# A two-layer graph network: beta moves from GpSimd to ScalarE's copy, slot tables are built by scans, the barrier between stages goes

## The chip, the cores and the metric

One core of a Trainium2 chip. The time is the device time of one execution in microseconds. The kernel before takes 3563.77 us, the median of 3 runs (3560.34 to 3568.41).

## The reference, cut to what matters

```python
# N = 50000 nodes, E = 12500 edges sorted by dst, width 128
h = relu(layernorm(x))
msg = relu(concat(h[src], edge_attr) @ W_msg + b_msg)
mean_msg = segment_sum(msg, dst) / max(counts, 1)          # counts: edges of each dst
y = concat(h, mean_msg) @ W_upd + b_upd
x1 = x + relu(layernorm(y) * gamma + beta + h)
h = relu(layernorm(x1)) @ Wemb
for l in range(3):                                          # 8 heads
    attn = segment softmax of clip(K[src] . Q[dst]) over V[src]
    h = layernorm(h + attn @ Wo[l] + bo[l]) * g1 + b1ln
    h = layernorm(h + relu(h @ W1[l] + b1) @ W2[l] + b2) * g2 + c2
return x1 + h
```

## The kernel before

**Tiles.** A tile is 512 rows of 128 columns, held as 128 partitions with 4 rows each. There are 98 node tiles and 25 slot tiles (chunks). A chunk c is 512 edges sorted by destination; its slot tile holds, for each edge place, the destination's row, updated with the running sum of the messages. The last place of a destination holds the true result, and it is written over the node's row at the very end.

**Three stages.** (1) *Sort* (0 to about 215 us): one-hot matmuls rank the edges, indirect DMAs put them in order. (2) *Update* (about 221 to 1191 us): 123 tiles, of `u_order`: 12 node tiles, then three node tiles and one slot tile for each chunk, then the rest of the node tiles. (3) *Layers* (from 1194 us): 3 layers of 123 tiles each, then the scatter of the last rows.

**Order.** Every engine runs a loop `for v in range(U_STEPS + U_DRAIN)` (136 steps) whose body calls its operations with fixed offsets; offset k means that tile v - k is treated. Nothing but semaphores joins the engines, and each engine takes its instructions in the order written. In step v of the update stage:
- VectorE: `statistics_y(v-5)` (batch statistics of the projected tile, from PSUM), `scales_of(v-1)` (reciprocal L1429, then the shift `x_sh` L1431, of what ScalarE's square root gave), `join(v-6)` (L1466 adds `x_based`, L1472 makes `x_out`, then its statistics), for chunks `message_statistics(v)`, `count_edges(v-1)` (a scan, L1495), `normalise_message(v-2)`, `invert_counts(v-4)`, `sum_messages(v-5)` (a scan, L1527), `average(v-8)`; then `scale_y(v-5)` (L1456), `statistics_x(v)`, `scales_of(v-7, "3")`.
- ScalarE: `keep_h(v-11)`, `keep_x(v-3)` (copies the transposed tile from PSUM to `x_T`, L1106), three square roots (L1076), `keep_message`, `normalise_x(v-2)`, `normalise_x1(v-8)`, `message_value`, `keep_x1(v-9)`.
- TensorE: `turn_x(v-3)`, `turn_message(v-3)`, `project_update(v-4)` (the bias row as a float32 matmul of 128x512 with the identity, L871, then the weights), `project_message(v-4)`, `embed(v-10)` (bias L897, then weights L899; PSUM banks 4 and 7 in turn), `turn_x1(v-9)` (L911).
- GpSimd: `add_beta(v-3)` (L682, `x_based = x_norm + beta`, 128x512 from SBUF to SBUF), eight indirect gathers of edge rows and four of node rows for each chunk, spread over steps, and `resolve` (L693): two lookups per step of the node-to-place map, 200 in all, which give `src_place` and `dst_place`.
- SyncE: loads of `x_in`, per chunk four small DMAs that take the edge counts through DRAM to a table of shares (L426, L434, L441, L450), and the stores of `x_out` and `h_out`.

**Chunk rhythm.** A chunk begins every 4 steps, from v = 10 to v = 106 (`m_begun`). A step's length is thus a mean over 4 steps; the program's pattern repeats after 4.

**Around it.** At step 6 VectorE builds `same` (L1398): for each of 12800 edge places whether the place before has the same destination, from `dst_sorted`, a table that one DMA writes to all 128 partitions (L479). All layer weights are loaded by SyncE ahead of the update loop (L485 to L490). Between update and layers stands a barrier: SyncE waits for every store and raises `stored` (L503), for which TensorE, ScalarE, VectorE and GpSimd wait; then TensorE folds biases through the weights (30 small matmuls, L929) and VectorE writes `folded` (L1565), and the first `load_rows` (L514) is issued.

**Layers.** In step v of a layer GpSimd does `rescale(v-7)` (L742, L747: two 128x512 operations) and then `gather_rows` for a chunk that begins 4 steps later (L731); TensorE's `turn_edges` (L946) needs these rows. In the last layer VectorE also adds `x1` (L1718).

## Time and profile before

| | us |
|---|---|
| median of 3 runs | 3563.77 |
| profiled execution | 3561.34 |
| its span, first to last instruction | 3559.6 |
| sort, until the first statistics of x | 221.1 |
| first and last store of `x_out` | 278.7 and 1178.3 |
| first load of a layer | 1193.8 |

The profiled execution is 1.74 us longer than its span and 2.43 us below the median. Busy times are those of the page; a step of the update stage is read from the stores of `x_out`, one per step, and a chunk's rhythm from the stores of its counts, one per 4 steps. A row of the windows has the stretch, its length, the busy us (and count) of PE, PEld, DVE, ACT and POOL, the granted clock of TensorE, the busy share of the DMA engines and GB/s. A row of the timeline has start, length, engine and line, and in brackets the idle time ahead of it and what ended it. A row of a group has busy us and mean ns, then the idle time. A row of waits has us in total, times, and the longest.

### The profile page before, as it was taken

What the parts mean: (1) busy time and instruction counts of PE and PEld (TensorE: products, weight loads), DVE (VectorE), ACT (ScalarE), POOL (GpSimd) and SP (SyncE); (2) the same over time, 40 slices, a digit from 0 to 9 for tenths busy, and PEclk for the clock granted to TensorE, in tenths of its full rate; (3) what the DMA queues carried; (4) which work ended last, traced back from release to release, by engine and by line L of the source; (5) the groups of instructions that cost most, each with busy time, mean ns of one, the idle gap of its engine ahead of it and who ended that gap; (6) DMA issues with size and microseconds to landing.
All of it is one profiled execution on the core that took longest, in us unless ns stands there. A gap on an engine that the chain in (4) does not pass through costs nothing.

```text
span 3559.6 us, 62755 instructions
## 1 busy us (share of the span) xinstructions
PE 3034.6 (85%) x16611; PEld 2173.9 (61%) x16611; DVE 2884.0 (81%) x7971; ACT 2552.3 (72%) x5795; POOL 2521.2 (71%) x2181
## 2 busy tenths in 40 slices
PE   7946778778778899999999999999998999999930
PEld 2324555555556667777777677777776666766620
DVE  8848999999998568888887788888888999999930
ACT  1536777777778778888888788888887777777720
POOL 2647888888861277887875878778757777878566
PEclk9978999999999999999999999999999999999965
DMA  2043444444443333333333333333335544545432
GB/s 83 1 139 102 129 127 125 130 128 129 131 125 109 116 105 113 107 114 112 106 109 111 116 106 114 113 106 115 107 111 154 145 145 142 152 143 151 134 105 80
DMA packets 276780, 417.48 MB, mean 117 GB/s; under 512 B 93923, under 2 KB 99059, under 8 KB 276197
## 3 DMA queue, kind: packets, MB, share of 16 engines
q1 hardware_dynamic: 234852, 349.17, 31.5%
q0 software_dynamic: 41600, 64.54, 7.2%
q8 instruction: 133, 2.18, 0.3%
q14 instruction: 195, 1.59, 0.1%
HBM read 244.12 MB, written 170.76 MB: 117 GB/s over the span
## 4 chain that ended last, share of the span: by engine, by line
DVE 26%; PE 26%; issue 16%; POOL 13%; ACT 8%; DMA 7%; SPq 3%; DVEq 0%; POOLq 0%; ACTq 0%
PE ps L1014 8%; DVE x_bn L319 6%; POOL n_out L747 4%; POOL n_scaled L742 3%; PE ps L1029 3%; PE ps L1028 3%; DVE x_sum L1456 3%; DVE n_norm L1707 3%; PE ps L991 2%; DMA dst_rows<-h_tab,dst_place 2%; DVE n_bn L319 2%; DVE x_out L1472 2%; DVE x_sum L1466 2%; POOL src_rows L731 2%; SPq L573 2%
## 5 line engine op out<-in xcount | busy, mean ns | idle before, releaser
L742 POOL TENSOR_TENSOR n_scaled<-n_norm,g_rows 128x512 f32<-128x512 f32 x369 | 481.2, 1304 | 352.6 <-DVE n_norm L1707 349.2
L1014 PE MATMUL ps<-n_T,w 128*128 128x512 f32 x1476 | 701.9, 598 | 11.3 <-ACT n_relu L1253 11.1
L1230 ACT ACTIVATE n_norm<-n_in,n_sh,n_rs 128x128 f32<-128x128 f32 x1476 | 604.0, 482 | 0.0
L747 POOL TENSOR_TENSOR n_out<-n_scaled,c_rows 128x512 f32<-128x512 f32 x369 | 530.7, 1438 | 102.0 <-POOL n_scaled L742 102.0
L1028 PE MATMUL ps<-w,n_relu 128*128 128x128 f32 x2952 | 570.8, 275 | 0.0
L1029 PE MATMUL ps<-w,n_relu 128*128 128x128 f32 x2952 | 570.7, 275 | 0.0
L1253 ACT ACTIVATE n_relu<-ps,folded 128x512 f32<-128x512 f32 x738 | 462.1, 678 | 94.8 <-PE ps L1014 93.4
L1707 DVE TENSOR_SCALAR n_norm<-ps,n_bn,n_rs 128x128 f32<-128x128 f32 x1476 | 504.0, 403 | 13.5
L1028 PEld LDWEIGHTS ps<-w,n_relu 128*128 128x128 f32 x2952 | 445.8, 191 | 106.4 <-issue 106.4
L1014 PEld LDWEIGHTS ps<-n_T,w 128*128 128x128 f32 x1476 | 270.5, 192 | 313.2 <-issue 312.5
L1029 PEld LDWEIGHTS ps<-w,n_relu 128*128 128x128 f32 x2952 | 448.2, 192 | 0.0
L319 DVE BATCH_NORM_STATS2 n_bn<-ps 128x6 f32<-128x256 f32 x738 | 279.0, 419 | 173.2 <-PE ps L1029 171.9
L1027 PE MATMUL ps<-ident,n_T 128*128 128x128 f32 x1476 | 402.3, 273 | 0.0
L731 POOL DMA_INDIRECT dst_rows<-h_tab,dst_place x300 | 319.0, 1063 | 97.5 <-issue 88.0
L731 POOL DMA_INDIRECT src_rows<-h_tab,src_place x300 | 326.1, 1087 | 45.1 <-issue 16.5
L1218 ACT ACTIVATE n_sd<-n_bn,eps 128x4 f32<-128x4 f32 x369 | 109.1, 296 | 315.8 <-DVE n_bn L319 315.7
L1242 ACT ACTIVATE n_T<-ps,folded,vec_cols 128x512 f32<-128x512 f32 x369 | 280.2, 759 | 2.2 <-PE ps L1003 2.1
L871 PE MATMUL ps<-b_wide,ident 128*128 128x512 f32 x246 | 148.9, 690 | 144.3 <-DVE x_sum L1456 134.4
L319 DVE BATCH_NORM_STATS2 n_bn<-n_in 128x6 f32<-128x256 f32 x738 | 271.2, 408 | 0.1
L1027 PEld LDWEIGHTS ps<-ident,n_T 128*128 128x128 f32 x1476 | 210.5, 143 | 88.3 <-issue 88.3
L682 POOL TENSOR_TENSOR x_based<-x_norm,beta_row 128x512 f32<-128x512 f32 x123 | 157.4, 1279 | 147.9 <-ACT x_norm L1095 146.2
L1076 ACT ACTIVATE x_sd<-x_bn,eps 128x4 f32<-128x4 f32 x369 | 84.2, 289 | 238.3 <-DVE x_bn L319 238.2
(186 smaller groups left out, 6887.6 us busy)
## 6 DMA issues: line engine op xcount, KB each, us to landing
n_in<-h_tab SPq DMA_DIRECT2D x294, 256.0 KB, 2.8
h_tab<-n_out SPq DMA_DIRECT2D x246, 256.0 KB, 3.2
x_tab<-x_out SPq DMA_DIRECT2D x123, 256.0 KB, 3.7
h_tab<-h_out SPq DMA_DIRECT2D x123, 256.0 KB, 3.1
n_add<-x_tab SPq DMA_DIRECT2D x123, 256.0 KB, 2.9
x_in<-in_x SPq DMA_DIRECT2D x97, 256.0 KB, 2.7
out<-n_out SPq DMA_DIRECT2D x97, 256.0 KB, 2.8
e_rinv<-inv_tab SPq DMA_DIRECT2D x600, 32.0 KB
```

What stands on the lines that cost most here:

```text
L319: ins = dve.bn_stats(out[:, j:j + 2, :].rearrange("p j k -> p (j k)"), rows[:, j:j + 2, :].rearrange("p j f -> p f j"))
L731: pool.indirect_dma_start(out=rows[:, j, :], out_offset=None, in_=tabs[l][:, :], in_offset=bass.IndirectOffsetOnAxis(ap=at, axis=0)).then_ ...
L742: pool.tensor_tensor(out=n_scaled[q][:, :, :], in0=n_norm2[q][:, :, :], in1=wide(g2_rows[:, l, :]), op=ALU.mult).then_inc(f["scaled"], 1)
L747: ins = pool.tensor_tensor(out=n_out[q][:, :, :], in0=n_scaled[q][:, :, :], in1=wide(c_rows[:, l, :]), op=ALU.add)
L1014: mm = pe.matmul(bank(1 + k), w1[:, l, k * P:(k + 1) * P], n_T[r % 4][:, :], start=True, stop=True)
L1027: pe.matmul(o, n_T[r % 4][:, c], ident[:, :], start=True, stop=False, is_transpose=True)
L1028: pe.matmul(o, n_relu[r % 4][:, 0, c], w2[:, l, 0, :], start=False, stop=False)
L1029: mm = pe.matmul(o, n_relu[r % 4][:, 1, c], w2[:, l, 1, :], start=False, stop=True)
L1230: ins = act.activation(n_norm[r % 4][:, j, :], n_in[r % 8][:, j, :], ACT.Identity, bias=n_sh[q][:, j:j + 1], scale=n_rs[q][:, j:j + 1])
L1242: act.activation(n_T[r % 4][:, :], bank(0), ACT.Identity, bias=folded[:, l, 5:6], scale=vec_cols[:, g:g + 1]).then_inc(f["turned_copy"], 1)
L1253: ins = act.activation(n_relu[r % 4][:, k, :], bank(1 + k), ACT.Relu, bias=folded[:, l, 3 + k:4 + k])
L1707: ins = dve.tensor_scalar(n_norm2[q][:, j, :], blocks(3 + r % 2)[:, j, :], n_mv2[q][:, j, 0:1], n_rs2[q][:, j:j + 1], ALU.subtract, ALU.mult)
```

## The change

1. **Beta.** `add_beta` and its ring `x_based` go. ScalarE's `keep_x` becomes an Identity activation with beta as a bias per partition, so `x_T` holds h + beta, transposed. TensorE's new `turn_back(v-5)` transposes it back into PSUM bank 7, and VectorE's L1466 adds that bank. What beta adds to the projection is taken off in the bias row (`b_row`), and `keep_x` waits for `based` where it waited for `proj`. The embedding uses bank 4 alone.
2. **Bias parts.** The two bias rows are split into three bfloat16 parts on partitions 0, 32 and 64, and one bfloat16 matmul over 96 partitions (`three_rows`) takes the place of each 128x512 float32 matmul with the identity.
3. **Slot tables by scans.** `count_edges`, `invert_counts` and the per-chunk DMAs through `count_tab` and `share_tab` go, `share_in` stays. In steps 3, 5 and 7 `line_tables` (13 VectorE instructions of 128x100 or smaller, two pairs of small transposes on TensorE) computes all shares and all `dst_place` values; three DMAs write and re-read them. `resolve` does 100 lookups, one per step.
4. **Pieces.** `same` is built in 5 pieces, in steps 8, 28, 48, 68 and 88, from 5 smaller broadcasts. The 17 loads of layer weights are issued one per step from step 31.
5. **Order.** VectorE's `join` comes ahead of `scales_of`. `gather_edges` comes two steps earlier. In the layers GpSimd issues `gather_rows` ahead of `rescale`.
6. **No barrier.** The wait of four engines for `stored` goes; each first use waits for what it needs. `load_rows(0)` to `(4)` are issued in steps 130 to 134 of the update loop, and only the first layer gather waits for `stored`. The fold of the biases is done in the update loop, at the 23rd chunk.

```diff
-        TABLES_AT = 6
+        FOLD_AT = EC - 3
...
+        piece_at = {u_place["slot", k * EC // PIECES] - U_LAG - 2: k for k in range(PIECES)}
+        weights_at = u_place["slot", 4]
+        rows_at = U_STEPS + 7
+        LINE_AT = 3
...
             def share_in(v):
                 c = m_begun.get(v)
...
-                    sp.wait_ge(m["inv_out"], 16 * (c + 1))
+                    if c == 0:
+                        sp.wait_ge(line_out, 32)
                     if c >= 2:
                         sp.wait_ge(m["mean"], c - 1)
-                    sp.dma_start(m_share[c % 2][:, :], share_tab[c].partition_broadcast(P)).then_inc(m["inv_in"], 16)
+                    sp.dma_start(m_share[c % 2][:, :], share_line[c * TILE:(c + 1) * TILE].partition_broadcast(P)
+                                 ).then_inc(m["inv_in"], 16)
...
-            sp.wait_ge(dst_line_out, 32)
-            sp.dma_start(dst_sorted[:, :], dst_line[0:EROWS].partition_broadcast(P)).then_inc(dst_line_in, 16)
-            sp.dma_start(dst_next[:, :, :], dst_line[1:EROWS + 1].rearrange("(c p j) -> p c j", p=P, j=R)
+            sp.dma_start(dst_line[0:R].unsqueeze(0), ending[0:1, :]).then_inc(dst_line_out, 16)
+            sp.dma_start(dst_line[R + EROWS:EROWS + 2 * R].unsqueeze(0), ending[0:1, :]).then_inc(dst_line_out, 16)
+            sp.wait_ge(dst_line_out, 48)
+            for k, at in enumerate((R, R + 1, R - 1)):
+                sp.dma_start(ln_d[:, k, :], dst_line[at:at + EROWS].rearrange("(p t) -> p t", p=P)
+                             ).then_inc(line_in, 16)
+            sp.dma_start(dst_piece[:, 1:PIECE + 1], dst_line[R:R + PIECE].partition_broadcast(P)
                          ).then_inc(dst_line_in, 16)
-            for t, v in ((wq[:, :, :], Wq.rearrange("l k f -> k l f")), (wk[:, :, :], Wk.rearrange("l k f -> k l f")),
-                         (wv[:, :, :], Wv.rearrange("l k f -> k l f")), (wo[:, :, :], Wo.rearrange("l k f -> k l f")),
-                         (w1[:, :, :], W1.rearrange("l k f -> k l f"))):
-                sp.dma_start(t, v).then_inc(weights_loaded, 16)
+            sp.dma_start(dst_next[:, :, :], dst_line[R + 1:R + EROWS + 1].rearrange("(c p j) -> p c j", p=P, j=R)
...
+            def load_piece(v):
+                k = piece_at.get(v)
+                if k:
+                    sp.wait_ge(tables_ready, 2 + k)
+                    sp.dma_start(dst_piece[:, :], dst_line[R + k * PIECE - 1:R + (k + 1) * PIECE
+                                                              ].partition_broadcast(P)).then_inc(dst_line_in, 16)
...
+            def load_weight(n):
+                if 0 <= n < len(weights):
+                    t, w = weights[n]
+                    sp.dma_start(t, w).then_inc(weights_loaded, 16)
...
                     r, _, l, n = t
-                    if r >= 8:
+                    if r < 8:
+                        sp.wait_ge(u["result"], U_STEPS)
+                    else:
                         sp.wait_ge(f["normed"], r - 7)
                     if l:
                         w = place_of["dense", l - 1, n]
                         sp.wait_ge(n_stored[w % 4], stores_before(w + 1, w % 4))
+                    else:
+                        w = u_place["node", n]
+                        sp.wait_ge(h_landed[w % 4], h_stores(w + 1, w % 4))
                     sp.dma_start(flat(n_in[r % 8]), rows_of(tabs[l], "dense", n)).then_inc(n_loaded[r % 8], 16)
+
+            for v in range(U_STEPS + U_DRAIN):
+                load_x(v + AHEAD)
+                load_places(v)
+                share_in(v - 5)
+                load_piece(v + 12)
+                load_weight(v - weights_at)
+                store_x1(v - 7)
+                store_h(v - 12)
+                if rows_at <= v < rows_at + AHEAD:
+                    load_rows(v - rows_at)
...
-            for v in range(AHEAD):
-                load_rows(v)
             for v in range(STEPS + DRAIN):
                 load_rows(v + AHEAD)
+                if v == 2:
+                    for q in range(4):
+                        sp.wait_ge(n_stored[q], stores_before(0, q))
+                        sp.wait_ge(h_landed[q], h_stores(U_STEPS, q))
+                    sp.sem_inc(u["stored"], 1)
...
-            def add_beta(v):
-
-                t = u_tile(v)
-                if t:
-                    r, kind, n = t
-                    wait_alone(pool, u["normed"], r + 1, pool_passed)
-                    if r >= 5:
-                        wait_alone(pool, u["summed"], r - 4, pool_passed)
-                    pool.tensor_tensor(out=x_based[r % 5][:, :, :], in0=x_norm[r % 4][:, :, :],
-                                       in1=wide(beta_row[:, :]), op=ALU.add).then_inc(u["based"], 1)
...
-                place, idx = ((src_place, src_idx), (dst_place, dst_idx))[part]
                 pool.indirect_dma_start(
-                    out=place[:, c, j:j + 1], out_offset=None, in_=map_tab[:, :],
...
-            resolved, lookups = 0, 2 * EC * R
+                    out=src_place[:, c, j:j + 1], out_offset=None, in_=map_tab[:, :],
+                    in_offset=bass.IndirectOffsetOnAxis(ap=src_idx[:, c, j:j + 1], axis=0)).then_inc(resolved_rows, 16)
...
+            resolved, lookups = 0, EC * R
             for v in range(U_STEPS + U_DRAIN):
-                add_beta(v - 3)
                 for part in range(R):
-                    gather_edges(v + 4 - part, part)
+                    gather_edges(v + 6 - part, part)
                 for part in range(R):
                     gather_x(v - part, part)
-                while resolved < lookups and resolved < 2 * (v - 2):
+                while resolved < lookups and resolved < v - 2:
                     resolve(resolved)
                     resolved += 1
-
-            wait_alone(pool, u["stored"], 1, pool_passed)
...
-                        wait_alone(pool, resolved_rows, 2 * 16 * EC * R, pool_passed)
+                        wait_alone(pool, resolved_rows, 16 * EC * R, pool_passed)
+                        wait_alone(pool, place_loaded, 16, pool_passed)
+                        wait_alone(pool, u["stored"], 1, pool_passed)
...
             for v in range(-5, STEPS + DRAIN):
-                rescale(v - 7)
                 for part in range(R):
                     gather_rows(v + 4 - part, part)
+                rescale(v - 7)
...
-                    pe.matmul(bank(target), ident[:, :], flat(b_wide), start=True, stop=False, skip_group_check=True)
+                    if r == 0:
+                        pe.wait_ge(centered, 4)
+                    pe.matmul(bank(target), three_rows[0:96, :], flat(b_parts)[0:96, :], start=True, stop=False,
...
+            def turn_back(v):
+                t = u_tile(v)
+                if t:
+                    r, kind, n = t
+                    if r:
+                        pe.wait_ge(u["summed"], r)
+                    for j in range(R):
+                        tr = pe.transpose(blocks(7)[:, j, :], x_T[r % 3][:, j * P:(j + 1) * P], ident[:, :])
+                    tr.then_inc(u["based"], 1)
...
-                    target = (4, 7)[r % 2]
+                    target = 4
                     pe.wait_ge(u["turned_copy3"], r + 1)
-                    if r >= 2:
-                        pe.wait_ge(u["embedded"], r - 1)
-                    pe.matmul(bank(target), ident[:, :], flat(bo0_wide), start=True, stop=False, skip_group_check=True)
+                    if r:
+                        pe.wait_ge(u["embedded"], r)
...
+                    pe.matmul(bank(target), three_rows[0:96, :], flat(bo0_parts)[0:96, :], start=True, stop=False,
...
-                        act.wait_ge(u["based"], r - 3)
...
                     if r >= 3:
-                        act.wait_ge(u["proj"], r - 2)
-                    act.copy(x_T[r % 3][:, :], bank(0)).then_inc(u["turned_copy"], 1)
+                        act.wait_ge(u["based"], r - 2)
+                    act.activation(x_T[r % 3][:, :], bank(0), ACT.Identity, bias=vec_cols[:, L * NV + 1:L * NV + 2]
...
+            def build_same(v):
+                k = piece_at.get(v)
+                if k is None:
+                    return
+                dve.wait_ge(dst_line_in, 16 * (k + 2))
+                if k == 0:
+                    dve.tensor_tensor(same_next[:, :, :], dst_s[:, :, :], dst_next[:, :, :],
+                                      ALU.is_equal).then_inc(tables_ready, 1)
+                    dve.wait_ge(tables_ready, 1)
+                    dve.scalar_tensor_tensor(last_idx[:, :, :], same_next[:, :, :], float(SKIP), dst_s[:, :, :],
+                                             ALU.mult, ALU.add).then_inc(tables_ready, 1)
+                    dve.memset(same[:, 0:1], 0.0)
+                at = k * PIECE
+                first = 0 if k else 1
+                dve.tensor_tensor(same[:, at + first:at + PIECE], dst_piece[:, 1 + first:PIECE + 1],
+                                  dst_piece[:, first:PIECE], ALU.is_equal).then_inc(tables_ready, 1)
+                dve.wait_ge(tables_ready, 3 + k)
...
                     r, kind, n = t
                     dve.wait_ge(u["scaled"], r + 1)
                     dve.wait_ge(u["based"], r + 1)
-                    dve.tensor_tensor(flat(x_sum[r % 3]), flat(x_sum[r % 3]), flat(x_based[r % 5]), ALU.add
+                    dve.tensor_tensor(flat(x_sum[r % 3]), flat(x_sum[r % 3]), bank(7), ALU.add
                                       ).then_inc(u["summed"], 1)
...
+            def line_tables(v):
+                made = [0]
+
+                def step(ins):
+                    made[0] += 1
+                    ins.then_inc(line_step, 1)
...
+                if v == LINE_AT:
+                    dve.wait_ge(line_in, 48)
+                    step(dve.tensor_tensor(ln_v[:, 0, :], ln_d[:, 0, :], ln_d[:, 1, :], ALU.is_equal))
+                    step(dve.tensor_tensor(ln_v[:, 1, :], ln_d[:, 0, :], ln_d[:, 2, :], ALU.is_equal))
+                    step(dve.scalar_tensor_tensor(ln_v[:, 0, :], ln_v[:, 0, :], float(FAR), num_i[:, :], ALU.mult,
+                                                  ALU.add))
+                    step(dve.scalar_tensor_tensor(ln_v[:, 1, :], ln_v[:, 1, :], -float(FAR), num_i[:, :], ALU.mult,
+                                                  ALU.add))
+                    step(dve.tensor_tensor_scan(ln_s[:, 0, ::-1], ones[:, 0:T], ln_v[:, 0, ::-1], 2.0 * FAR, ALU.mult,
+                                                ALU.min))
+                    step(dve.tensor_tensor_scan(ln_s[:, 1, :], ones[:, 0:T], ln_v[:, 1, :], -2.0 * FAR, ALU.mult,
+                                                ALU.max))
...
             for v in range(U_STEPS + U_DRAIN):
-                if v == TABLES_AT:
-                    make_tables()
+                build_same(v)
                 statistics_y(v - 5)
+                join(v - 6)
                 scales_of(v - 1, "", x_bn, x_sd, x_rs, x_sh, "normed")
-                join(v - 6)
                 message_statistics(v)
-                count_edges(v - 1)
+                line_tables(v)
                 normalise_message(v - 2)
-                invert_counts(v - 4)
                 sum_messages(v - 5)
+                fold_rows(v - 5)
                 average(v - 8)
                 scale_y(v - 5)
                 statistics_x(v)
                 scales_of(v - 7, "3", x_bn3, x_sd3, x_rs3, x_sh3, "normed3")
-
```

## Rows read from the trace of the kernel before

**Rows 1.** The page, part 1: busy time and share of each engine.
```profile
PE 3034.6 (85%) x16611; PEld 2173.9 (61%) x16611; DVE 2884.0 (81%) x7971; ACT 2552.3 (72%) x5795; POOL 2521.2 (71%) x2181
```
**Rows 2.** One line's instructions: the stores of x_out, the first and last start.
```profile
L457 SPq DMA_DIRECT2D x_tab<-x_out x123: 319/426/1682, 278.7 to 1178.3; - x123
```
**Rows 3.** Timeline, SyncE queue: stores of the counts of chunks 0 and 22.
```profile
311.62 0.24 SPq L426 DMA_DIRECT2D count_tab<-m_den  x1
...
993.96 0.24 SPq L426 DMA_DIRECT2D count_tab<-m_den  x1
```
**Rows 4.** Windows, one in the update stage, one in a layer.
```profile
435.60:466.60 31.00, 24.53 (x134) 17.89 (x133) 28.02 (x81) 22.60 (x60) 25.43 (x25) 0.94 0.42 127
1450.00:1850.00 400.00, 391.91 (x2233) 290.74 (x2233) 334.41 (x869) 331.97 (x689) 320.00 (x261) 1.00 0.37 110
```
**Rows 5.** Timeline, GpSimd, one step: start, length, then the instruction.
```profile
669.96 1.28 POOL L682 TENSOR_TENSOR x_based<-x_norm,beta_row 128x512 f32<-128x512 f32 x1
...
672.66 0.95 POOL L658 DMA_INDIRECT m_edge<-in_edge_attr,edge_idx  x1 [0.30 <-issue]
...
677.54 1.28 POOL L682 TENSOR_TENSOR x_based<-x_norm,beta_row 128x512 f32<-128x512 f32 x1
```
**Rows 6.** Timeline, VectorE, the same time.
```profile
669.44 1.83 DVE L1431 SCALAR_TENSOR_TENSOR x_sh<-x_bn,x_rs 128x4 f32<-128x4 f32 x1
...
672.71 0.16 DVE L1431 SCALAR_TENSOR_TENSOR x_sh<-x_bn,x_rs 128x4 f32<-128x4 f32 x1
```
**Rows 7.** Groups of VectorE, 434.6 to 930.6 us (64 steps): busy, mean ns, idle before.
```profile
L1431 DVE SCALAR_TENSOR_TENSOR x_sh<-x_bn,x_rs 128x4 f32<-128x4 f32 x128 | 59.1, 462 | 4.4
...
L1466 DVE TENSOR_TENSOR x_sum<-x_sum,x_based 128x512 f32<-128x512 f32 x64 | 44.3, 691 | 0.0
L1429 DVE RECIPROCAL x_rs<-x_sd 128x4 f32<-128x4 f32 x128 | 21.6, 168 | 35.6 <-ACT x_sd L1076 35.6
L1495 DVE TENSOR_TENSOR_SCAN m_den<-same,m_den,ones 128x512 f32<-128x512 bf16 x16 | 20.3, 1267 | 0.0
```
**Rows 8.** Timeline, VectorE: the start of one step.
```profile
407.88 0.76 DVE L319 BATCH_NORM_STATS2 x_bn<-ps 128x6 f32<-128x256 f32 x2
409.19 0.18 DVE L1429 RECIPROCAL x_rs<-x_sd 128x4 f32<-128x4 f32 x1 [0.56 <-ACT x_sd L1076]
...
409.49 0.69 DVE L1466 TENSOR_TENSOR x_sum<-x_sum,x_based 128x512 f32<-128x512 f32 x1
```
**Rows 9.** Single lines, ns min/median/max: a VectorE add from PSUM, ScalarE with bias and as copy.
```profile
L1659 DVE TENSOR_TENSOR n_in<-ps,dst_rows x75: 675/679/684, 1329.3 to 3385.1; 128x512 f32<-128x512 f32 x75
...
L1123 ACT ACTIVATE m_val<-ps,vec_cols x25: 664/667/687, 334.5 to 1077.4; 128x512 f32<-128x512 f32 x25
...
L1106 ACT COPY x_T<-ps x123: 559/585/606, 227.7 to 1164.8; 128x512 f32<-128x512 f32 x123
```
**Rows 10.** Timeline, TensorE: bias matmul, embedding and four transposes of one step.
```profile
657.12 1.02 PE L897 MATMUL ps<-bo_wide,ident 128*128 128x512 f32 x2
657.99 1.05 PE L899 MATMUL ps<-w_emb,x_T 128*128 128x128 f32 x8
658.88 0.60 PE L911 MATMUL ps<-ident,x_norm 128*128 128x128 f32 x4
```
**Rows 11.** Timeline, start of the update stage, SyncE's queue and VectorE.
```profile
228.23 19.11 SPq L485 DMA_DIRECT2D wq<-in_L_gnn_Wq  x1
...
260.23 0.76 DVE L319 BATCH_NORM_STATS2 x_bn<-x_in 128x6 f32<-128x256 f32 x2 [22.19 <-DMA x_in<-in_x]
...
261.37 13.48 DVE L1398 TENSOR_TENSOR same<-dst_sorted 128x12799 bf16<-128x12799 int32 x1
```
**Rows 12.** Waits, ScalarE, 1194 to 1202 us: who waited for whom, us, times, longest.
```profile
ACT n_sd L1209 <- DVE n_bn L319: 10.1, 1, 10.1
```
**Rows 13.** Waits, TensorE: stretches 1330 to 1860 and 2060 to 2580 us.
```profile
PE ps L946 <- DMA dst_rows<-h_tab,dst_place: 9.6, 19, 0.8
...
PE ps L946 <- DMA dst_rows<-h_tab,dst_place: 11.5, 21, 2.5
```

329 lines of the change are left out of this document (191 added, 138 removed).

## The prediction, made before the changed kernel was run

> **What bounds the kernel now.** I read the busy shares first [rows 1]: no engine is full over the span, TensorE has 85%, VectorE 81%, GpSimd 71%. Shares over the span mix stages, so the next views are two windows, one in the update stage and one in a layer [rows 4]. In the layer TensorE is busy 391.9 of 400 us: it is the bound there. In the update stage TensorE has 24.5 of 31.0 us and VectorE 28.0. The change lies almost wholly in the update stage, so the question is what sets its length.
>
> The stage runs 899.6 us from the first to the last store of x_out, over 122 steps [rows 2]. Its chunk rhythm is (993.96 - 311.62) / 22 = 31.02 us per four steps [rows 3], 7.75 us per step. Two engines sit on that figure together. GpSimd: from one addition of beta to the next lie 677.54 - 669.96 = 7.58 us, filled with that addition and five indirect DMAs [rows 5]. VectorE: 28.0 us of instructions, and in each step an idle 0.56 us for ScalarE's square root, 35.6 us in 64 steps [rows 7], that is 2.2 us in four: 30.2 of 31.0 us.
>
> VectorE's busy time is itself inflated by GpSimd. A shift of 128x4 elements, L1431, took 1.83 us at 669.44 and ended just as GpSimd's addition of 1.28 us from 669.96 ended; the same instruction at 672.71, over an indirect DMA of GpSimd, took 0.16 us [rows 5, 6]. Its mean is 462 ns against those 160 [rows 7], so two per step lose 0.60 us, 2.4 us in four steps.
>
> **The change part by part.**
>
> *Beta off GpSimd.* GpSimd loses four additions per four steps (about 1.4 us each with what follows) and, through the halved lookups, four of 20 indirect DMAs. Sixteen are left; five took 677.54 - (669.96 + 1.28) = 6.3 us, 1.26 each [rows 5], so 20.2 us in four steps. It stops being a pace-maker for any rhythm above that. VectorE loses the 2.4 us of exclusion. L1466 now reads PSUM. The nearest row is an add of PSUM and SBUF of the same size, 679 ns [rows 9], against 691 now [rows 7]; I take no difference. The Trainium skill has a rule that speaks against this step (VectorE: DVE Perf Modes, the TRN2 errata): a VectorE instruction pays about 62 cycles more for a PSUM source than for an SBUF one, by which 123 additions would cost some 8 us more, as an estimate from that page; the two rows do not show it, and they decide.
>
> ScalarE pays for the bias: 667 ns with one against 585 as a copy [rows 9], 0.08 us per step, 0.3 in four. It has 22.6 of 31.0 us now [rows 4], so 23.0 after. TensorE gains four transposes, 0.44 us from start to start (the embedding's 0.89 and the bias's 0.87 are read the same way), 0.60 to the end [rows 10].
>
> *Join ahead of the shifts.* VectorE's idle gap goes: the statistics' start at 407.88 to the reciprocal's at 409.19 is 1.31 us, where two such instructions need 0.68 [rows 8]. With the three join instructions (2.1 us) between them ScalarE has its square root done. So 0.63 us per step, 2.5 in four. What is late next: ScalarE may now lag by about 1.5 us behind the statistics before VectorE waits again.
>
> *Bias parts.* Two passes (1.02 us) become one bfloat16 pass. No 96-row bfloat16 matmul of 512 columns is in the rows here, so its bounds are zero and one of two passes, 0.44 us of the 0.87 from start to start. With two such matmuls and the transposes of 0.44 TensorE falls by 0.4 to 1.3 us per step, to 19 to 23 us of now 24.5 in four; I take 21, as a pass at 0.25. TensorE waits in this stage, so this is worth nothing by itself.
>
> *Slot tables.* Per chunk a scan of 1.27 us goes, 1.18 from start to start, and a reciprocal behind which 0.08 us is saved: 1.26 us in four steps. Three of the four small DMAs of SyncE go, which carried no wait of VectorE; nothing.
>
> *Sum for one chunk rhythm:* 31.02 - 2.4 - 2.5 - 1.26 = 24.8 us on VectorE, with ScalarE at 23.0, TensorE near 21 and GpSimd at 20.2. VectorE bounds it. ScalarE is 93% of it and its chunk work falls into other steps than VectorE's: in the step with the copies of a message ScalarE has some 6.3 us and VectorE 5.3, a lag of 1.0 us, below the 1.5 allowed. I add 0.5 us for lags that don't fit: 25.3 us.
>
> *Added waits.* TensorE's turn_back waits for the previous tile's L1466, early in VectorE's step; queued behind it are embed and turn_x1, for which ScalarE's keep_x1 waits. L1466 ends 1.4 us into the step; 0.44 + (0.25 to 0.5) + 0.89 + 0.60 and a hand-over of 0.3 put turn_x1 at about 4.0 us, and ScalarE reaches keep_x1 at about 4.4: its 22.6 us less 1.8 for a chunk's three copies [rows 4, 9] leave 5.2 per step, of which three copies of 0.5 (start to start) lie behind that point, and it starts 0.8 us into the step, behind the statistics. Covered by 0.4 us; without that cover it costs what is missing, per step. Bank 4 alone for embed waits for keep_h, the first instruction of ScalarE's step: covered. SyncE's load_piece waits for a table built 8 steps earlier: nothing. TensorE's wait for the folded biases stands once, ahead of a chunk's transposes.
>
> *The start.* In the kernel before, the loads of x queue behind a table of 6.5 MB and all weights: the queue stood 19.11 us, and VectorE idled 22.19 us; then one instruction of 13.48 us built `same` [rows 11]. Both go from there: 35.7 us. Back come the beta row and the splits, 24 small instructions, less two wide ones that go, and ten of the line tables' 13. None is in the trace; their bounds per instruction are 0.16 us (the 128x4 shift [rows 6]) and 0.38 (half the pair of 128x256 [rows 8]). I take 0.25, nearer the small ones: 34 x 0.25 - 0.8 = 7.7 us. So 28 us less, bounds 23 and 31.
>
> *The loop from first to last store.* The gap: 0.63 x 122 = 77. The exclusion: 0.60 over some 100 steps = 60. Scans and reciprocals: 1.26 x 25 = 32. Added: `same` in five pieces, 13.5 again, the last line tables 1, the fold's 11 small instructions 1.5, in all 16; lags 0.5 x 25 = 12.5. Net 77 + 60 + 32 - 16 - 12.5 = 140 us less. The bounds are ends of the lags: 0 gives 153; a rhythm of 27 us (ScalarE and TensorE in the loop) gives 97.
>
> *The barrier.* ScalarE waited 10.1 us at its first instruction of the layers [rows 12], for loads issued only after the last store and for the fold. Loads now go out in steps 130 to 134, while the last tiles are embedded. 11 us less (bounds 6 and 15).
>
> *The layers.* GpSimd's cycle keeps its order, but each gather goes out one rescale earlier, up to a step of 6 us. TensorE waited for gathers 9.6 and 11.5 us in two stretches of 530 and 520 us of the first two layers [rows 13], 21 us in all, where it is otherwise the bound. I take 20 us less. Bounds: 40 less, the same rate over the 2200 us of layers with chunks, and nothing if rescale, now up to 2.5 us later, holds up what follows, in the last layer the addition of x1.
>
> *Sum:* 28 + 140 + 11 + 20 = 199 us. 3561.3 - 199 = 3362.3 for the profiled execution; with 2.4 us to the median 3365.
>
> **Rivals.** (A) *ScalarE takes over.* It is 93% of the new rhythm, each of its steps begins with a transpose of TensorE's and ends with one. For: its cover of 0.4 us above is thin. Against: it has idle time in every window shown. At 27 us the loop gives 97 in place of 140: 3408. (B) *Exclusion stays.* GpSimd's indirect DMAs read their indices from SBUF too; if the stalls of L1431 move to them, the 60 us are not gained: 3425. Against it is the 0.16 us at 672.71 [rows 6]. The Trainium skill's rule (SBUF — State Buffer, Who interferes with whom) is that a VectorE instruction with two SBUF inputs and a GpSimd instruction that reads SBUF exclude each other for a whole instruction, which would take in such a DMA; that row does not show it. (C) *The new gather order hurts.* If rescale's delay puts VectorE's last-layer addition against GpSimd's operations more often, 20 us gained turn into some 20 lost: 3405. (D) *Slower.* The back transpose, the embedding, ScalarE's copies and VectorE's join could close into one loop per step, each engine waiting for the next in turn: 0.7 + 0.7 (statistics, join) + 0.44 + 1.2 + 0.6 (TensorE) + 0.5 + 0.5 + 0.7 + 0.5 (ScalarE) + 2.5 (VectorE's rest) + 0.5 (hand-overs) = 8.8 us against 899.6 / 122 = 7.37 now. The loop would take 175 us more, the other three terms still give 59 back: 3680. It decides from a step of 7.37 + 59 / 122 = 7.86 us. For it: turn_back is new and stands ahead of all that feeds ScalarE. Against: by the program's order what ScalarE copies at its step's end is used by VectorE a step later, so the loop spans two steps and allows 4.4 us each.
>
> **How the numbers follow.** Forecast 3365: 0.70. A 0.12, B 0.05, C 0.08, D 0.05, of which 0.02 end within 0.2% and 0.03 beyond. The terms' bounds, taken as independent, put the forecast between about 3330 and 3400; A, B and C lie at 3405 to 3425, and the range takes them in: 3325 to 3425. A change within 0.2% (7 us) is what a measurement of this kernel can't tell from none. Faster 0.95, same 0.02, slower 0.03.
>
> **What would show it.** The stores of x_out: first at about 250, last at about 1010, 25.3 us per four steps between. L1431 at 160 ns throughout; L1429 with no idle ahead of it; L1466 at 680 ns. VectorE busy above 95% in the chunk stretch, GpSimd near 60%. ScalarE's first layer instruction within 3 us of its last of the update. TensorE without waits for dst_rows in the layers, its layer rhythm shorter by 0.5 us per chunk. The prediction is wrong if ScalarE waits for TensorE's turn_x1 every step and VectorE for ScalarE, or if the layers' stretch gets longer.

## The result and the profile after

The changed kernel takes 3341.82 us, the median of 4 runs (3336.97 to 3342.99), the kernel before 3562.06 (4 runs beside it). The ratio is 0.9379, with a 95% interval of 0.936 to 0.9397. Forecast were 3365 us, range 3325 to 3425. The profiled execution has a span of 3335.2 us against 3559.6: 224.4 us less, where the sum had 199.

The page of the changed kernel, part 1, answers to [rows 1]:

```profile
PE 2906.6 (87%) x16863; PEld 2152.1 (65%) x16863; DVE 2814.1 (84%) x7962; ACT 2554.9 (77%) x5795; POOL 2298.5 (69%) x1958
```

The stores of x_out (answers to [rows 2]) and the square roots of ScalarE's layers, single lines of the changed kernel:

```profile
L468 SPq DMA_DIRECT2D x_tab<-x_out x123: 315/431/2173, 247.4 to 997.6; - x123
...
L1275 ACT ACTIVATE n_sd<-n_bn,eps x369: 283/298/309, 1010.3 to 3167.5; 128x4 f32<-128x4 f32 x185
```

The same square roots in the kernel before:

```profile
L1209 ACT ACTIVATE n_sd<-n_bn,eps x369: 283/298/308, 1201.5 to 3391.7; 128x4 f32<-128x4 f32 x185
```

The two numbers at the end are the starts of the first and the last one. These rows with [rows 2] cut the gain into the four terms of the sum:

| stretch | before | after | less | predicted |
|---|---|---|---|---|
| start, to the first store | 278.7 | 247.4 | 31.3 | 28 |
| first to last store | 899.6 | 750.2 | 149.4 | 140 |
| last store to first layer instruction | 23.2 | 12.7 | 10.5 | 11 |
| layers, to the end of the span | 2358.1 | 2324.9 | 33.2 | 20 |

The rhythm is read from two stores that lie 24 chunks apart, the 13th and 109th after the first. Timeline, SyncE's queue, kernel before:

```profile
374.27 0.44 SPq L457 DMA_DIRECT2D x_tab<-x_out  x1
...
1110.45 0.43 SPq L457 DMA_DIRECT2D x_tab<-x_out  x1
```

The same of the changed kernel:

```profile
326.85 0.43 SPq L468 DMA_DIRECT2D x_tab<-x_out  x1
...
645.96 0.32 SPq L468 DMA_DIRECT2D x_tab<-x_out  x1
...
720.27 0.32 SPq L468 DMA_DIRECT2D x_tab<-x_out  x1
...
934.35 1.33 SPq L468 DMA_DIRECT2D x_tab<-x_out  x1
```

(934.35 - 326.85) / 24 = 25.3 us per four steps, against 30.7 in the kernel before (the 31.02 of [rows 3] leaves out the slightly shorter last chunks). In the changed kernel this mean holds four of the five pieces of `same` (2.82 us each) and the fold, which the kernel before has outside this stretch. The second and third store lie 12 steps apart without a piece between them: (720.27 - 645.96) / 3 = 24.77 us, to be held against the 31.02. Windows of the changed kernel, with the columns of [rows 4]:

```profile
645.96:720.27 74.31, 60.26 (x427) 51.95 (x426) 72.13 (x231) 68.02 (x181) 52.36 (x48) 1.00 0.56 178
500.00:800.00 300.00, 240.08 (x1647) 209.30 (x1646) 290.76 (x908) 265.92 (x703) 206.09 (x188) 0.97 0.52 165
...
1250.00:1650.00 400.00, 394.19 (x2245) 291.27 (x2244) 342.42 (x869) 332.78 (x689) 319.49 (x260) 1.00 0.37 110
```

In the update stage VectorE is busy 290.8 of 300 us and is the one bound; ScalarE has 89%. In the layers TensorE went from 391.9 to 394.2 of 400. The groups of VectorE in the changed kernel, 434.6 to 850 us (they answer to [rows 7]):

```profile
L1575 DVE SCALAR_TENSOR_TENSOR x_out<-x_sum,x_in 128x512 f32<-128x512 f32 x66 | 45.7, 693 | 2.3
L1569 DVE TENSOR_TENSOR x_sum<-x_sum,ps 128x512 f32<-128x512 f32 x65 | 43.6, 670 | 0.0
L1534 DVE SCALAR_TENSOR_TENSOR x_sh<-x_bn,x_rs 128x4 f32<-128x4 f32 x131 | 21.3, 163 | 4.5
L1532 DVE RECIPROCAL x_rs<-x_sd 128x4 f32<-128x4 f32 x132 | 21.0, 159 | 0.0
...
L1638 DVE TENSOR_SCALAR m_norm<-m_src,m_bn,m_rs 128x128 f32<-128x128 f32 x68 | 19.2, 357 | 0.6
...
L1501 DVE TENSOR_TENSOR same<-dst_piece 128x2560 bf16<-128x2560 int32 x3 | 8.5, 2818 | 0.0
```

The shift is down from 462 to 163 ns, the reciprocal's idle time is gone, and the join from PSUM takes 670 ns where it took 691.

### The profile page after: what moved, and what is told of

The parts are those of the page before. It is cut to its first block, busy times and chain, and to the rows that moved or that the text cites. A ratio compares the mean times of both kernels' runs of the same rounds, so it can differ in the third digit from the quotient of the medians.

```text
span 3335.2 us, 62762 instructions
## 1 busy us (share of the span) xinstructions
PE 2906.6 (87%) x16863; PEld 2152.1 (65%) x16863; DVE 2814.1 (84%) x7962; ACT 2554.9 (77%) x5795; POOL 2298.5 (69%) x1958
## 3 DMA queue, kind: packets, MB, share of 16 engines
q1 hardware_dynamic: 231974, 349.26, 33.2%
## 4 chain that ended last, share of the span: by engine, by line
PE 39%; DVE 30%; issue 15%; ACT 6%; DMA 4%; POOL 3%; SPq 2%; DVEq 1%; POOLq 0%; ACTq 0%
PE ps L1077 12%; DVE x_bn L335 6%; PE ps L1096 5%; PE ps L1095 5%; PE ps L1050 4%; DVE n_bn L335 4%; DVE n_norm L1833 4%; DVE x_sum L1559 3%; PE ps L1094 3%; DVE x_out L1575 2%; PE ps L1033 2%; POOL sorted_tab L672 2%; DVE x_sum L1569 2%; PE ps L1064 2%; SPq L604 2%
## 5 line engine op out<-in xcount | busy, mean ns | idle before, releaser
L767 POOL TENSOR_TENSOR n_out<-n_scaled,c_rows 128x512 f32<-128x512 f32 x369 | 542.0, 1469 | 102.3 <-POOL n_scaled L762 102.3
L1077 PEld LDWEIGHTS ps<-n_T,w 128*128 128x128 f32 x1476 | 263.2, 191 | 325.9 <-issue 325.3
L751 POOL DMA_INDIRECT dst_rows<-h_tab,dst_place x300 | 326.0, 1087 | 97.4 <-issue 69.6
L335 DVE BATCH_NORM_STATS2 n_bn<-ps 128x6 f32<-128x256 f32 x738 | 279.3, 420 | 121.2 <-PE ps L1096 115.9
L751 POOL DMA_INDIRECT src_rows<-h_tab,src_place x300 | 318.2, 1061 | 44.7 <-issue 14.9
L1810 DVE SCALAR_TENSOR_TENSOR n_sh<-n_bn,n_rs 128x4 f32<-128x4 f32 x369 | 228.8, 620 | 12.8
L1064 PE MATMUL ps<-ident,n_norm 128*128 128x128 f32 x1476 | 224.3, 275 | 14.4 <-ACT n_norm L1296 14.4
L704 POOL DMA_INDIRECT x_in<-in_x,dst_x x100 | 116.4, 1164 | 136.3 <-DVE x_out L1575 113.5
```

The lines of the kernel that those rows point to most:

```text
L335: ins = dve.bn_stats(out[:, j:j + 2, :].rearrange("p j k -> p (j k)"), rows[:, j:j + 2, :].rearrange("p j f -> p f j"))
L751: pool.indirect_dma_start(out=rows[:, j, :], out_offset=None, in_=tabs[l][:, :], in_offset=bass.IndirectOffsetOnAxis(ap=at, axis=0)).then_ ...
L767: ins = pool.tensor_tensor(out=n_out[q][:, :, :], in0=n_scaled[q][:, :, :], in1=wide(c_rows[:, l, :]), op=ALU.add)
L1064: tr = pe.transpose(blocks(0)[:, j, :], n_norm[r % 4][:, j, :], ident[:, :])
L1077: mm = pe.matmul(bank(1 + k), w1[:, l, k * P:(k + 1) * P], n_T[r % 4][:, :], start=True, stop=True)
```

## The experiments

All medians in one table. "Rhythm" is read as above; the layers are the sum of the three layers, each from its first to its last copy of a transposed tile (n_T), which leaves out their ends. The third layer takes 738 to 747 us in kernels whose layers are the same code, and the profiled execution of the changed kernel is among the shortest; differences of up to 10 us in the last column are therefore no effect. The medians of the kernel before, run beside each group of experiments, lie between 3557.65 and 3563.48 us; a difference of up to 6 us between two medians is therefore no proof by itself. In the changed kernels the rhythm includes the pieces of `same` and the fold, 0.5 us per four steps; in the kernels before it does not.

| kernel | median us | first store | first to last store | rhythm | layers |
|---|---|---|---|---|---|
| before | 3562.06 | 278.7 | 899.6 | 30.7 | 2186.6 |
| before, join first | 3560.85 | 280.7 | 904.1 | 31.2 | 2185.3 |
| before, no addition on GpSimd | 3495.79 | 281.0 | 841.1 | 28.6 | 2176.4 |
| the same, join first | 3435.27 | 281.0 | 778.2 | 26.5 | 2183.9 |
| changed | 3341.82 | 247.4 | 750.1 | 25.3 | 2153.7 |
| changed, join last | 3431.76 | 248.8 | 840.1 | 28.4 | 2157.3 |
| changed, old gather order | 3367.93 | 247.0 | 748.9 | 25.3 | 2183.9 |
| changed, barrier | 3348.04 | 247.4 | 749.9 | 25.3 | 2155.5 |
| changed, weights first | 3347.00 | 253.3 | 750.9 | 25.3 | 2154.5 |
| changed, GpSimd multiplies | 3376.63 | 247.8 | 783.2 | 26.7 | 2161.2 |
| changed, GpSimd fills | 3344.96 | 247.8 | 752.5 | 25.4 | 2161.5 |
| changed, x_sh on GpSimd | 3350.96 | 247.4 | 755.5 | 25.7 | 2163.8 |
| changed, x_sh and x_sh3 on GpSimd | 3385.35 | 248.0 | 792.0 | 26.9 | 2163.8 |
| changed, scores later | 3313.62 | 247.4 | 749.7 | 25.3 | 2132.9 |

### The order of the join, from both sides

In the changed kernel it is undone, in the kernel before it is done alone:

```diff
-                join(v - 6)
                 scales_of(v - 1, "", x_bn, x_sd, x_rs, x_sh, "normed")
+                join(v - 6)
```

> The changed kernel with VectorE's join put back behind scales_of; nothing else differs. My theory: VectorE is the bound of the update stage (97 of 100 us busy), and the join is what covers ScalarE's square root. An idle of about 0.6 us ahead of the first reciprocal comes back in each of 122 steps, the rhythm goes from 25.3 to about 27.8 us per four steps, and the median from 3342 to about 3419 us (+77). Rival: ScalarE, 89 of 100 us busy, leads less once VectorE slows, its square root is then done sooner and only part of the gap comes back: +30 to +40 us, 3375 to 3380.

> The kernel before with only VectorE's order changed: join ahead of scales_of. My theory: two engines sat on the 31 us of a chunk's rhythm together, and GpSimd's chain of 7.58 us per step (an addition and five indirect DMAs) does not get shorter by this; so it gains little, at most 15 us of 3562: 3547 to 3562, and VectorE idles elsewhere. Rival: VectorE alone was the bound, the idle of 0.56 us ahead of the reciprocal is pure loss, and 60 to 77 us go: 3485 to 3500.

Undone in the changed kernel it costs 90 us (3431.76); done alone in the kernel before it brings nothing (3560.85, ratio 0.9994, 0.9983 to 1.0004). The first is more than the 77 of the prediction. VectorE's waits in that kernel, 434.6 to 850 us:

```profile
DVE x_rs L1532 <- ACT x_sd L1143: 37.3, 59, 1.6
```

In three of four steps of a chunk the timeline has an idle time of 0.56 us, and with the lost overlap with the end of the statistics that is the 0.63 of the prediction; in the fourth the idle time is 0.78 us. In the timelines, from one statistics of y to the one four steps on, VectorE takes 27.6 us where the changed kernel takes 24.8: 2.8 us more, not 2.5.

The second agrees with GpSimd setting the pace before. GpSimd's groups in the kernel before, 434.6 to 930.6 us (496 us, 64 steps); the last column is idle time and what ended it:

```profile
L682 POOL TENSOR_TENSOR x_based<-x_norm,beta_row 128x512 f32<-128x512 f32 x64 | 81.9, 1280 | 1.1
L693 POOL DMA_INDIRECT dst_place<-map_tab,dst_idx x76 | 77.8, 1024 | 23.2 <-issue 20.1 <-ACT x_norm L1095 3.1
L670 POOL DMA_INDIRECT x_in<-in_x,dst_x x64 | 71.4, 1115 | 19.5 <-issue 19.5
L658 POOL DMA_INDIRECT m_src<-in_x,src_idx x64 | 61.7, 963 | 10.2 <-issue 10.2
L658 POOL DMA_INDIRECT m_edge<-in_edge_attr,edge_idx x64 | 60.4, 944 | 19.5 <-issue 19.5
L693 POOL DMA_INDIRECT src_place<-map_tab,src_idx x52 | 53.8, 1035 | 15.9 <-issue 14.0 <-ACT x_norm L1095 1.8
```

Busy are 407.0 us, the gaps ahead of the DMAs are 88.3 more, nearly all of them "issue", and the addition's 1.1: together 496.4 of 496. GpSimd was full at a busy share of 82%, and hardly waited for anybody (3.1 + 1.8 us for ScalarE). With the join first, VectorE's saved time turned into holding and waiting. Its groups in the kernel before with the join first, 500 to 800 us:

```profile
L1472 DVE SCALAR_TENSOR_TENSOR x_out<-x_sum,x_in 128x512 f32<-128x512 f32 x38 | 37.1, 976 | 1.3
L1431 DVE SCALAR_TENSOR_TENSOR x_sh<-x_bn,x_rs 128x4 f32<-128x4 f32 x76 | 32.5, 427 | 2.6
...
L319 DVE BATCH_NORM_STATS2 m_bn<-m_src 128x6 f32<-128x256 f32 x18 | 6.9, 422 | 23.6 <-DMA m_edge<-in_edge_attr,edge_idx 23.6
```

x_out takes 976 ns where it took 692, since the addition now meets it (one of 1.86 us stood beside the addition at 611.2 us), and the message's statistics wait 23.6 us for GpSimd's gathers.

### GpSimd's addition left out of the kernel before

```diff
-                add_beta(v - 3)
...
-                        act.wait_ge(u["based"], r - 3)
...
-                    dve.wait_ge(u["based"], r + 1)
-                    dve.tensor_tensor(flat(x_sum[r % 3]), flat(x_sum[r % 3]), flat(x_based[r % 5]), ALU.add
+                    dve.tensor_tensor(flat(x_sum[r % 3]), flat(x_sum[r % 3]), flat(bo0_wide), ALU.add
```

Both kernels of this section leave relu(layernorm(x)) and beta out of the sum; they serve for the times alone.

> The kernel before without GpSimd's addition: add_beta and its waits go, and the join adds a constant tile of the same size in SBUF (bo0_wide), so relu(layernorm(x)) and beta are missing from the sum; VectorE's order is the old one. My theory after the run with the join alone: GpSimd was busy or issuing for the whole 31 us and is down to 20 x 1.26 = 25.2 us per four steps; VectorE sets the rhythm with its idle of 0.6 us per step still in it: 31.0 - 2.4 = 28.6 us at most, 24 rhythms less 2.1 to 2.6 us and the rest of the stage in proportion, median 3490 to 3505. Rival: the exclusion is with GpSimd's indirect DMAs too; then L1431 stays near 460 ns, the rhythm near 30.5, and the median above 3545.

> As the run without GpSimd's addition, and with VectorE's join ahead of scales_of. With GpSimd off the bound the order should now be worth what it is worth in the changed kernel (90 us there, 0 in the kernel before): a rhythm of 26.0 us per four steps with the two scans still in it, median about 3400 to 3420. Rival: what the order brings needs the other parts of the change too (halved lookups, since 20 indirect DMAs take 25.2 us with their issue gaps and GpSimd again meets VectorE): then the rhythm stops at 27 us or above and the median at 3440 or above.

3495.79 (62 us less than its own runs of before, 3557.65) and 3435.27 (122 less). The first is as expected: the rhythm is 28.6 and the shift takes 171 ns over indirect DMAs alone, so the exclusion does not stay with them. The second lies between the two: the order is worth 60 us here, not 90, the rhythm stops at 26.5 where the theory had 26.0 and the rival 27 or more, and the median is above the theory's 3420 and below the rival's 3440. The rival's mechanism is in the trace. Of VectorE's waits in it, 434 to 850 us:

```profile
DVE m_bn L319 <- DMA m_edge<-in_edge_attr,edge_idx: 14.7, 8, 1.9
```

A window of it, with the columns of [rows 4], and the first of GpSimd's waits in that window:

```profile
500.00:800.00 300.00, 261.44 (x1471) 194.41 (x1469) 280.70 (x877) 250.25 (x668) 232.26 (x223) 0.98 0.47 147
...
POOL dst_place L693 <- issue: 19.2, 63, 0.3
```

GpSimd is busy 232.3 of 300 us with 223 indirect DMAs, 1.04 us each, and the 0.3 us of issue ahead of each add up to 67.9: nothing is left. 26.5 / 20 = 1.33 us per DMA is the pace of a full GpSimd, above the 1.26 of the prediction. So the parts pull one after another: without the addition VectorE becomes the bound, and the order then brings 60 us until GpSimd is full again. What lets the rest through must take indirect DMAs off GpSimd, as the halved lookups do; no run halved them alone.

### The exclusion, put back into the changed kernel

```diff
+            def extra(v):
+                t = u_tile(v)
+                if t and t[0] >= 20:
...
+                    pool.tensor_tensor(out=ones[:, :], in0=ones[:, :], in1=ones[:, :], op=ALU.mult).then_inc(extra_done, 1)
...
+                extra(v - 3)
```

> The changed kernel with one more instruction on GpSimd in each step from tile 20 on (103 in all): ones = ones * ones, 128x512 float32, two inputs and one output in SBUF, as long as the former addition of beta (1.28 us), at the former place. Nobody uses its result and nobody waits for it. GpSimd gets to about 23.5 of 25.3 us per four steps, so it does not set the pace. My theory (exclusion on SBUF): VectorE's shift L1534, 163 ns now, again ends only when GpSimd's instruction ends, in two of its runs per step in the mean by 0.30 us each: +0.6 x 103 = 62 us, median 3404, and L1534's mean near 460 ns. Rival: in the kernel before it was the occupancy of GpSimd that set the pace, and the exclusion alone is absorbed; then +10 us at most, with L1534 below 250 ns.

> As the run with one more instruction on GpSimd per step from tile 20 on, but it fills ones with 1.0 (128x512, written only) in place of multiplying it with itself. The multiplication cost 35 us: L1648 (m_norm, 128x128, one tensor in SBUF) went from 357 to 601 ns and L1544 (x_sh) from 163 to 220. Theory A: they are held up by GpSimd's reads of SBUF; a filling does not read, both stay at 357 and 163 ns, and the median is within 8 us of 3342. Theory B: any GpSimd instruction on SBUF holds them up for its length; then both are longer again, and the cost is 35 us times the ratio of the lengths.

The multiplication costs 35 us, between the two theories, and not where either put it. Two groups of VectorE in that kernel, 500 to 800 us:

```profile
L1648 DVE TENSOR_SCALAR m_norm<-m_src,m_bn,m_rs 128x128 f32<-128x128 f32 x44 | 23.6, 601 | 0.4
L1544 DVE SCALAR_TENSOR_TENSOR x_sh<-x_bn,x_rs 128x4 f32<-128x4 f32 x89 | 19.6, 220 | 3.1
```

Timeline of the same kernel, one shift and the multiplication beside it:

```profile
544.43 1.09 DVE L1544 SCALAR_TENSOR_TENSOR x_sh<-x_bn,x_rs 128x4 f32<-128x4 f32 x1
...
544.45 1.05 POOL L726 TENSOR_TENSOR ones<-ones 128x512 f32<-128x512 f32 x1
```

4 x (601 - 357) + 8 x (220 - 163) ns = 1.43 us per four steps; the rhythm went up by 1.36. That GpSimd got full again is no rival here: VectorE is busy 291.3 of 300 us in this kernel (500 to 800 us) and waits for nobody, while GpSimd waits 14.6 us for ScalarE. The exclusion is real (the shift ends when GpSimd's instruction ends), but which instruction pays depends on what stands beside it: the shift in the kernel before, x_out with the join first, m_norm here. The 0.6 us per step of the prediction was a property of that phase, not of the pair of instructions.

The filling costs 3 us, within the measurement. The same groups of VectorE with it:

```profile
L1544 DVE SCALAR_TENSOR_TENSOR x_sh<-x_bn,x_rs 128x4 f32<-128x4 f32 x93 | 15.1, 163 | 3.2
L1648 DVE TENSOR_SCALAR m_norm<-m_src,m_bn,m_rs 128x128 f32<-128x128 f32 x48 | 15.0, 439 | 0.4
```

x_sh, with two inputs in SBUF, is not held up (163 ns), m_norm, with one tensor in SBUF, partly is (439 ns in place of 357): theory A for the one, theory B for the other. The filling is also shorter, 0.54 us against 1.05. The Trainium skill (SBUF — State Buffer, Who interferes with whom) tells these cases apart: two SBUF inputs collide with a GpSimd instruction that reads SBUF and not with one that only writes it; a tensor_scalar collides with GpSimd when it runs in a two-port mode. The 220 and 163 ns of x_sh agree with it; the 601 and 439 of m_norm do if it runs in such a mode, which no run here shows.

### The layers' order and one step beyond

```diff
+                rescale(v - 7)
                 for part in range(R):
                     gather_rows(v + 4 - part, part)
-                rescale(v - 7)
```

> The changed kernel with the layers' order on GpSimd put back: rescale, then gather_rows. My theory: the 33 us that the layers lost all come from this order, because TensorE waited 48.2 us for gathered rows before and 3.7 us now, and 11.5 us of that went over to waits for e_kq. The layers' stretch goes back to about 2358 us from 2325, the median to about 3375. Rival: the layers got shorter since the loads and the fold are done when they begin, and the cycle is merely shifted against the gathers; then the order is worth 10 us at most, and the median is at most 3352.

3367.93, 26 us more; the three layers take 2183.9 us, as in the kernel before. TensorE's waits from 1000 to 3400 us in the kernel before (us in all, times, longest):

```profile
PE ps L946 <- DMA dst_rows<-h_tab,dst_place: 48.2, 60, 6.8
...
PE ps L974 <- DVE e_kq L1579: 17.1, 23, 1.5
PE ps L1014 <- ACT n_relu L1253: 11.1, 30, 1.0
PE ps L1003 <- ACT n_norm L1230: 10.7, 11, 5.0
```

In the changed kernel:

```profile
PE ps L1033 <- DVE e_kq L1705: 28.6, 64, 1.8
PE ps L1064 <- ACT n_norm L1296: 14.4, 27, 3.8
PE ps L1077 <- ACT n_relu L1319: 12.6, 36, 1.0
...
PE ps L1005 <- DMA dst_rows<-h_tab,dst_place: 3.7, 4, 1.6
```

And with the old order put back into it:

```profile
PE ps L1005 <- DMA dst_rows<-h_tab,dst_place: 47.1, 60, 6.7
PE ps L1033 <- DVE e_kq L1705: 14.4, 20, 1.5
```

The waits for gathered rows fell by 44.5 us, those for e_kq rose by 11.5 and those for n_norm and n_relu by 5.2. The difference is 27.8 us; the layers lost 33 in the profiled execution, and by the medians of this run the order is worth 26. A wait for a multiplication of VectorE took their place, and TensorE has other work there. So in the last run score_heads goes back behind two operations:

```diff
-                score_heads(v - 3)
                 project_value(v - 4)
                 project_out(v - 11)
+                score_heads(v - 3)
                 expand(v - 4)
```

> The changed kernel with one step of TensorE's layer order changed: score_heads goes behind project_value and project_out. In the layers of the changed kernel TensorE waited 28.6 us, 64 times, for VectorE's e_kq, the largest wait that is left there, 0.45 us in the mean and 1.8 at the longest; project_out is 1.7 us of work that needs neither. VectorE takes the scores 4.5 us after their start, so a start 1.7 us later does not hold it. My theory: TensorE is the bound of the layers, nearly all of the wait goes: 20 to 28 us less, median 3314 to 3322. Rival: what TensorE does not wait for here it waits for elsewhere (for n_relu and n_norm, as when the waits for gathered rows went), since ScalarE and VectorE are about as far: 10 us less at most, 3332 or more.

3313.62 us, median of 5 runs (3310.7 to 3317.42), 0.9297 of its runs of before (0.9283 to 0.931): 28 us below the changed kernel. TensorE's waits in it, same stretch:

```profile
PE ps L1064 <- ACT n_norm L1296: 13.2, 27, 3.8
PE ps L1077 <- ACT n_relu L1319: 11.8, 34, 0.6
...
PE ps L1033 <- DVE e_kq L1705: 1.7, 2, 1.1
```

The rival fell: the waits for ScalarE did not grow. The first two layers lose 10.6 and 10.9 us. The third doesn't get shorter against the changed kernel's profiled execution, whose third layer was among the shortest (above), so the other 7 us of the 28 between the medians are not located.

### Start and transition

```diff
-                load_weight(v - weights_at)
...
+            for n in range(len(weights)):
+                load_weight(n)
             for v in range(U_STEPS + U_DRAIN):
```

> The changed kernel with the 17 loads of layer weights issued ahead of the update loop, where the kernel before had them; the 6.5 MB table stays away. Theory of the prediction: loads of x queue behind table and weights alike, so part of the 31 us of the start comes back: the weights' share of the queue's 28 us is 8.0 us of issuing (17 x 0.47) plus their transfers, +8 to +15 us, 3350 to 3357. Rival: the queue stood 19.11 us for the table alone, five tiles of x are already loaded when the weights go out, and they cost 3 us at most: 3345 at most.

3347.00, 5 us more, between the two; the medians alone would not show it, but the first store comes 5.9 us later. VectorE's wait in that kernel, 215 to 330 us:

```profile
DVE x_bn L335 <- DMA x_in<-in_x: 5.4, 1, 5.4
```

In the kernel before it idled 22.19 us there [rows 11]. So the weights were some 5 of them. The rest, some 17, falls to the 6.5 MB table by difference; no run has put it back.

The barrier was put back with all four waits and with the five loads behind it:

```diff
-                if rows_at <= v < rows_at + AHEAD:
-                    load_rows(v - rows_at)
...
+            pe.wait_ge(u["stored"], 1)
...
+            act.wait_ge(u["stored"], 1)
```

> The changed kernel with the barrier put back: SyncE raises stored right after the update loop, TensorE, ScalarE, VectorE and GpSimd wait for it, and the first five loads of the layers go out behind it; the fold of the biases stays in the update loop. My theory: of the 23.2 us from the last store of x_out to ScalarE's first instruction of the layers 10.5 went, the larger part for the loads and the stores, 2 to 3 us for the fold, so this gives back 6 to 8 us: 3348 to 3350. Rival: the fold was most of it, and the stores have landed by then: within 3 us of 3342. Other rival: with the waits in place the first gathers go out later too, and TensorE waits for them: 12 us or more.

3348.04, 6 us more; from the last store to the first n_T pass 23.8 us, against 17.2 in the changed kernel and 27.7 before. So 6.6 of the 10.5 us are the barrier with its loads, 4.0 are left for the fold that moved (no run moved it alone).

### Work moved to GpSimd's spare time

```diff
+            def shift_of(v, key, bn, rs, sh, users):
...
+                    wait_alone(pool, u["rstd" + key], r + 1, pool_passed)
...
+                    pool.tensor_tensor(out=sh[q][:, :], in0=bn[q][:, :, 1], in1=rs[q][:, :], op=ALU.mult
...
+                    pool.tensor_tensor(out=sh[q][:, :], in0=minus[:, :], in1=sh[q][:, :], op=ALU.mult
...
+                shift_of(v - 1, "", x_bn, x_rs, x_sh, "normed")
```

> The changed kernel with the shift of the first normalisation (mean times reciprocal times -1, 128x4) moved from VectorE to GpSimd, as two 128x4 multiplications at the start of its step; ScalarE uses it one step later. My theory: VectorE is the bound (97 of 100 us), the instruction takes 0.195 us from start to start, GpSimd has room for 1.2 us more per step: rhythm 24.5 in place of 25.3 us, 0.195 x 122 = 24 us less, median 3318. Rival: GpSimd's shift stands behind four indirect DMAs of 1.3 us each, comes more than a step late, ScalarE waits for it and VectorE for ScalarE: no gain or a loss, 3342 or more, with ScalarE's waits for x_sh in the trace.

> As the last one, with the shift of the third normalisation (x_sh3) on GpSimd too, at the end of its step. ScalarE uses this one in the next step after some 3 us. My theory: if GpSimd keeps up, VectorE loses 0.39 us per step and ScalarE, at 22.4 us per four steps, becomes level with it at 23.8 to 24: median 3300 to 3310. Rival: GpSimd now waits for VectorE twice per step, 18 + 5 us of DMAs and issue gaps and 4 x 2 x 0.5 us of shifts exceed the rhythm, and it sets the pace: 3342 or more.

3350.96 and 3385.35: the rival both times. Of the first, ScalarE's waits, 500 to 800 us:

```profile
ACT x_norm L1181 <- POOL x_sh L735: 34.4, 34, 3.7
```

VectorE's busy share fell to 93% (279.3 of 300 us), but the shift stands behind four indirect DMAs in GpSimd's queue, ScalarE waits up to 3.7 us for it, and VectorE for ScalarE's square roots (13.6 us). GpSimd has no idle time left either: in the same 300 us it is busy 224.0 and the gaps ahead of its instructions are 76.3, in the second kernel 215.0 and 85.3. Whether the lateness or the full engine costs the 9 and 44 us is not told apart. Free time on an in-order engine is not free at the moment at which a short chain needs it.

## Why the prediction was right, and where it was not

**The stage's rhythm: the sum was right, the lags did not come, and the equal 25.3 is luck.** 25.3 us were forecast and 25.3 is the measured mean, but they are not the same thing. The forecast is 24.8 us for VectorE and 0.5 for lags, with the pieces of `same` and the fold booked apart. The measured mean has these in it, 13.0 us in 24 rhythms. A rhythm without them takes 24.77 us, 24.0 of it busy (72.13 / 3): VectorE's sum, and no lag on top. So the 12.5 us set aside for lags were not needed. The loop lost 149.4 us where 140 were forecast, nearer to the 153 that the prediction has for no lags. The terms behind the sum are less sound. The prediction had GpSimd and VectorE on the 31 us together and credited each part on VectorE's side on its own. The order of the join, 77 us there, is worth 0 in the kernel before, 60 without the addition, 90 in the changed kernel. The sum held since the change also takes GpSimd from 31.0 to some 22 us (206.1 busy and 53.6 of issue gaps in 300); the order alone would have been forecast wrong by all of its 77. The scans (32 us), the bias parts and the pieces rest on the rows alone, as no run took one of them back.

**The exclusion: right size for a partly wrong reason.** 60 us were forecast, 62 came from leaving the addition out. But in the kernel before these us were not free to take: GpSimd was full, and its relief and VectorE's came together. As a price on VectorE alone it is 35 us in the changed kernel, for 103 instructions of 1.05 us in place of 1.28.

**The gap: undersized by 13 us.** 0.63 us was read from one gap; over four steps it is 2.8 us in place of 2.5, and the remaining 0.3 of the rhythm's 3.1 was not traced. The tail without chunks gained less than counted: its 13 steps are 4.7 us shorter, not 8.2. In the kernel before VectorE waited for the square root in only eight of them, 4.4 us in all. With a gap of 90 us and no lags the sum would be 166 us, some 17 more than the loop lost, so the other terms together brought less than forecast. Which of them is open; the exclusion cost 35 us when it was put back, not 60.

**GpSimd near 60% busy: missed, 69%.** Its DMAs were counted at 1.26 us with their gaps; they are busy 1.10 us each (206.09 / 188), and another 0.3 is issue. It still leaves room.

**The layers: mis-sized, 33 us (26 by the medians) in place of 20.** The mechanism is shown by the reversed order. The step that failed is the sum of waits: two stretches had 21 us, taken as the size; all layers had 48.2, of which 11.5 came back as waits for e_kq and 5.2 as waits for ScalarE. These other waits were not foreseen.

**The start: 31 in place of 28.** The two pieces that go (35.7 us) were right, by difference. What comes back is then 4.4 us in place of 7.7: the splits delay the first statistics by 5.7 us (226.8 against 221.1), and most of the line tables' ten instructions lie where VectorE waits for ScalarE's square roots anyway (7.0 us up to 330).

**The barrier: right, 10.5 against 11.** 6.6 of it is shown by putting it back, the fold's part is what is left. ScalarE's first layer instruction starts at 1010.30, 0.48 us after the start of its last of the update.

**What was hidden, as said.** The join from PSUM takes 670 ns, so the 8 us more by the rule of the Trainium skill (VectorE: DVE Perf Modes, the TRN2 errata) did not come. TensorE is busy 20.3 of 25.3 us (forecast 21) and never bounds the stage. turn_back waits for the join (67.9 us in all), but ScalarE waits only 3.4 us in 300 for keep_x1's transposes: rival D did not come up. ScalarE has 0.89 of the rhythm and its longest waits are for VectorE (30.5 us in 300), so A fell too; B fell with the 163 ns, C with the reversed order.
